# Arccos attention: splitting the unit vectors before they are spread, and doing ScalarE's passes for two units in a row

### Which function is being tuned?

```python
def _L3_attn_ref(x, w_qkv, b_qkv, w_out, b_out):   # x is the layer-normed residual, 2 x 256 x 128 per pass
    qkv = x @ w_qkv.T + b_qkv
    q, k, v = jnp.split(qkv, 3, axis=-1)
    to_heads = lambda t: t.reshape(B, S, NUM_HEADS, HEAD_DIM).transpose(0, 2, 1, 3)
    q = _l2norm(to_heads(q))
    k = _l2norm(to_heads(k))
    v = to_heads(v)
    cos = jnp.einsum('bhsd,bhtd->bhst', q, k)
    g_dist = jnp.arccos(jnp.clip(cos, -1.0 + EPS, 1.0 - EPS)) * SPHERE_RADIUS
    attn_score = (1.0 + g_dist / BANDWIDTH ** 0.5) ** (-D_INTRINSIC - ALPHA)
    n_r = jnp.sum(attn_score, axis=-1)
    n_c = jnp.sum(attn_score, axis=-2)
    k_tilde = (n_r ** (-A))[..., :, None] * attn_score * (n_c ** (-A))[..., None, :]
    probs = k_tilde / jnp.maximum(jnp.sum(k_tilde, axis=-1, keepdims=True), 1e-12)
    out = jnp.einsum('bhst,bhtd->bhsd', probs, v)
    out = out.transpose(0, 2, 1, 3).reshape(B, S, H)
    return out @ w_out.T + b_out
```

### What was edited?

The unit vectors of queries and keys are first split into a rounded high part and a low part (128 x 512 each) and then spread over the head groups by fp32r matmuls, as the other attentions do it; before, they were spread by fp32 matmuls and then split (128 x 2048). A unit takes other heads than before, and its PV products go to four groups of rows of two half banks in turn, in place of two groups of rows of two full banks. ScalarE does each of its six passes for units u and u + 1 in a row. The orders of steps for the loop and for the two backs are new on all three engines (ScalarE's are shown).

```diff
--- before.py
+++ after.py
@@ -64,7 +64,7 @@
 STAGES = {
     "masks": [("mask_q", P), ("before", P), ("ones", P)],
     "lora": [("scale", 6 * P), ("la", 6 * P), ("lb", 6 * P)],
-    "const": [("ident", P), ("blk8", P), ("esel", GROUPS * P), ("keep_k", P), ("mean", P), ("centre", P),
+    "const": [("ident", P), ("blk8", P), ("keep_k", P), ("mean", P), ("centre", P),
               ("den", HPG * P), ("dense", HPG * P), *((n, GROUPS * P) for n in SPLITS),
               ("max_rows", GROUPS), ("q_low", 1), ("q_sign", 1), ("k_low", 1), ("k_sign", 1), ("m_low", 1), ("m_sign", 1), ("w_low", 1), ("w_sign", 1), ("p_low", 1), ("p_sign", 1), ("expert_rows", EXPERTS),
               ("iota", SLOTS + 1), ("eps5", 1), ("eps6", 1), ("eps56", 1), ("half", 1), ("one", 1), ("ln1024", 1), ("lin_eps", 1)],
...
@@ -201,16 +199,15 @@
         2, 11, 2, 2, 2, 2, 5, 8, 4, 1, 6, 4, 1, 3, 2, 3, 2, 1, 2, 2, 4, 2, 2, 2, 2, 2, 2, 2, 2, 2, 1, 7,
     ),
     "both": (
-        1, 3, 2, 2, 2, 4, 3, 1, 1, 1, 1, 4, 2, 2, 2, 3, 2, 2, 2, 2, 3, 3, 2, 1, 2, 1, 19, 4, 2, 2, 3, 2, 2, 7,
-        1, 2, 1, 5, 1, 5, 1, 4, 1, 5, 3, 6, 2, 3, 2, 3, 4, 2, 1, 16, 2, 2, 11, 1, 2, 1, 3, 1, 2, 1, 2, 1, 3, 1,
-        2, 1, 2, 1, 2, 1, 3, 2, 2, 1, 2, 2, 2, 4, 2, 2, 2, 2, 2, 1, 2, 2, 5, 3, 5, 3, 1, 2, 3, 7, 4, 2, 2, 3, 2,
-        2, 6, 2, 2, 3, 1, 1,
+        1, 3, 2, 2, 2, 4, 3, 1, 1, 1, 1, 4, 2, 2, 2, 3, 2, 2, 2, 2, 3, 3, 2, 1, 2, 1, 12, 2, 2, 2, 2, 2, 3, 5,
+        2, 2, 3, 5, 2, 9, 1, 2, 1, 5, 1, 5, 1, 1, 1, 8, 3, 17, 2, 1, 3, 1, 3, 1, 1, 6, 2, 1, 2, 1, 2, 1, 2, 1,
+        14, 1, 12, 2, 2, 1, 2, 1, 2, 3, 2, 1, 2, 1, 2, 1, 2, 2, 11, 3, 3, 5, 2, 2, 2, 3, 2, 2, 4, 2, 2, 5, 4, 2,
+        1, 4,
     ),
     "backs": (
-        1, 1, 2, 2, 2, 2, 4, 4, 1, 1, 1, 1, 2, 1, 2, 1, 5, 2, 7, 2, 1, 3, 1, 9, 25, 2, 2, 2, 2, 2, 2, 2, 3, 5,
-        2, 2, 3, 5, 1, 5, 2, 2, 3, 2, 3, 5, 2, 2, 3, 3, 5, 1, 1, 2, 4, 3, 3, 3, 2, 10, 1, 5, 1, 3, 1, 2, 2, 1,
-        2, 1, 1, 1, 1, 1, 1, 3, 3, 1, 1, 1, 1, 1, 1, 3, 3, 1, 1, 1, 1, 1, 1, 3, 3, 6, 3, 3, 5, 5, 2, 2, 3, 3, 2,
-        2, 2, 2, 1, 3, 2, 2, 2, 2, 2, 3, 3, 1, 1,
+        1, 1, 2, 2, 2, 2, 4, 4, 1, 1, 1, 1, 2, 1, 2, 1, 5, 2, 7, 2, 1, 3, 1, 9, 22, 2, 3, 2, 2, 2, 4, 2, 3, 5,
+        2, 2, 3, 3, 1, 4, 5, 3, 3, 4, 2, 2, 3, 3, 5, 2, 3, 3, 4, 1, 1, 8, 1, 2, 1, 3, 1, 5, 1, 5, 1, 2, 1, 1, 2,
+        1, 1, 1, 3, 6, 1, 3, 1, 1, 4, 1, 2, 1, 5, 8, 3, 3, 12, 5, 2, 3, 5, 5, 2, 2, 4, 13,
     ),
...
@@ -737,21 +734,6 @@
                 dve.wait_ge(ps_sig.sem, ps_sig.at(turn, s, 4 if s == "linear" and ps_sig is h.k_ps else 3))
                 nc.vector.tensor_copy(into[:, 2:4, :], h.ps[:, 2:4, :]).then_inc(ready.sem, 1)
 
-        def split_queries_dve(dve, h, turn, s, src):
-            for c in range(2):
-                two = slice(2 * c, 2 * c + 2)
-                yield
-                dve.wait_ge(h.q_split.sem, h.q_split.at(turn, s, c + 1))
-                split_dve(dve, src[:, two, :], h.high[:, two, :], "q_low", h.q4r[:, two, :], h.q_ready)
-
-        def split_keys_dve(dve, h, turn, s, src):
-            for c in range(2):
-                two = slice(2 * c, 2 * c + 2)
-                yield
-                dve.wait_ge(h.k_split.sem, h.k_split.at(turn, s, c + 1))
-                split_dve(dve, src[:, two, :], h.high[:, two, :], "k_low", h.k4r[:, two, :], h.k_ready)
-
-
 
         def mset(m):
 
@@ -904,7 +886,7 @@
 
         def clear_ps(bank):
 
-            nc.tensor.matmul(bank, ident_bf[:], zero_bf[:].broadcast_to([P, TOK]), start=True, stop=False,
+            nc.tensor.matmul(bank, ident_bf[:], zero_bf[:].broadcast_to([P, bank.shape[-1]]), start=True, stop=False,
                              skip_group_check=True)
 
         def linear_pv_pe(pe, h, turn, s, e):
@@ -1225,6 +1207,10 @@
 
 
 
+        def pass_of(u, n):
+
+            return ARC_STEPS * (u - u % 2) + 2 * n + u % 2 + 1
+
         def arccos_pe(pe, h, turn, s):
             yield
             pe.wait_ge(*weights_of(s))
@@ -1237,18 +1223,15 @@
                 yield
                 pe.wait_ge(h.arc_sq.sem, h.arc_sq.at(turn, s, i + 1))
                 nc.tensor.matmul(h.ps[:, bank, :], C("blk8"), square[:], start=True, stop=True).then_inc(h.arc_norm_ps.sem, 1)
-            for i, unit in enumerate((h.y, h.z)):
-                yield
-                pe.wait_ge(h.arc_unit.sem, h.arc_unit.at(turn, s, i + 1))
+            for i, (split, tables) in enumerate(((h.q_split, ("q_of_high", "q_of_low")), (h.k_split, ("k_of_high", "k_of_low")))):
+                yield
+                pe.wait_ge(split.sem, split.at(turn, s, 2))
                 if i == 0:
                     pe.wait_ge(h.v_ready.sem, h.v_ready.at(turn, s))
                     pe.wait_ge(h.arc_floor.sem, h.arc_floor.at(turn, s, 2))
-                for g in range(GROUPS):
-                    if i == 1 and g % 2 == 0:
-                        pe.wait_ge(h.q_ready.sem, h.q_ready.at(turn, s, g // 2 + 1))
-                    last = nc.tensor.matmul(h.ps[:, g, :], C("esel")[:, g * P:(g + 1) * P], unit[:], start=True, stop=True)
-                    if g % 2:
-                        last.then_inc(h.head_ps.sem, 1)
+                else:
+                    pe.wait_ge(h.q_ready.sem, h.q_ready.at(turn, s, 2))
+                spread_pe(h, 2 * i, tables, h.head_ps)
             for u in range(UNITS):
                 if u > 1:
                     yield
@@ -1281,15 +1264,14 @@
 
             yield
             pe.wait_ge(h.vs_ready.sem, h.vs_ready.at(turn, s, u + 1))
-            for j in range(HPG):
-                if j % 2 == 0:
-                    clear_ps(h.ps[:, 2 + j // 2, :])
-                for kt in range(2):
-                    for g2 in range(2):
+            for g2 in range(2):
+                clear_ps(h.ps[:, 2 + g2, 0:SEQ])
+            for kt in range(2):
+                for g2 in range(2):
+                    for j in range(HPG):
                         w = ((kt * HPG + j) * 2 + g2) * SEQ
-                        last = nc.tensor.matmul(h.ps[rows(2 * (u % 2) + g2, V1), 2 + j // 2, j % 2 * SEQ:(j % 2 + 1) * SEQ],
-                                                h.vs[:, kt, HPG * g2 + j, :], h.cosines[:, u % 2, w:w + SEQ],
-                                                start=False, stop=(kt == 1), skip_group_check=True)
+                        last = nc.tensor.matmul(h.ps[rows(j, V1), 2 + g2, 0:SEQ], h.vs[:, kt, HPG * g2 + j, :],
+                                                h.cosines[:, u % 2, w:w + SEQ], start=False, stop=(kt == 1), skip_group_check=True)
             last.then_inc(h.pv_ps.sem, 1)
 
         def arccos_act(act, h, turn, s):
@@ -1311,35 +1293,37 @@
                 table(LN_EXP)
                 act.wait_ge(h.arc_ln.sem, h.arc_ln.at(turn, s, i + 1))
                 nc.scalar.activation(rn[:], rn[:], ACT.Exp, scale=-0.5, bias=C("ln1024")).then_inc(h.arc_rn.sem, 1)
-            for i, (sign, high) in enumerate((("q_sign", h.q_split), ("k_sign", h.k_split))):
-                yield
-                for c in range(2):
-                    two = slice(2 * c, 2 * c + 2)
-                    yield
-                    act.wait_ge(h.head_ps.sem, h.head_ps.at(turn, s, 2 * i + c + 1))
-                    high_act(act, h.ps[:, two, :], h.high[:, two, :], sign, high)
+            for i, (unit, split) in enumerate(((h.y, h.q_split), (h.z, h.k_split))):
+                yield
+                act.wait_ge(h.arc_unit.sem, h.arc_unit.at(turn, s, i + 1))
+                nc.scalar.activation(halves_of(h, 2 * i), unit[:], ACT.Copy).then_inc(split.sem, 1)
+            for i, (into, ready) in enumerate(((h.q4r, h.q_ready), (h.k4r, h.k_ready))):
+                yield
+                act.wait_ge(h.head_ps.sem, h.head_ps.at(turn, s, 2 * i + 1))
+                nc.scalar.activation(into[:, 0:2, :], h.ps[:, 0:2, :], ACT.Copy).then_inc(ready.sem, 1)
 
             steps = [(ACT.Ln, 0.5, "half", LN_EXP), (ACT.Tanh, -0.25, None, None), (ACT.Sqrt, 1.0, None, None),
                      (ACT.Arctan, 1.0, None, None), (ACT.Ln, 4.0, "one", LN_EXP), (ACT.Exp, GEO_POWER, None, LN_EXP)]
-            for u in range(UNITS):
-                cosines = h.cosines[:, u % 2, :]
+            for u0 in range(0, UNITS, 2):
                 for n, (func, scale, bias, in_table) in enumerate(steps):
-                    yield
-                    table(in_table)
-                    if n == 0:
-                        act.wait_ge(h.cos_ready.sem, h.cos_ready.at(turn, s, 2 * u + 2))
-                    else:
-                        act.wait_ge(h.arc_pass.sem, h.arc_pass.at(turn, s, ARC_STEPS * u + n))
-                    if bias is None:
-                        nc.scalar.activation(cosines, cosines, func, scale=scale).then_inc(h.arc_pass.sem, 1)
-                    else:
-                        nc.scalar.activation(cosines, cosines, func, scale=scale, bias=C(bias)).then_inc(h.arc_pass.sem, 1)
+                    for u in (u0, u0 + 1):
+                        cosines = h.cosines[:, u % 2, :]
```

(41 more changed lines are left out.)

### What did one profiled run look like?

One profiled execution on the slowest core, in us unless ns is written; L12 is line 12 of the kernel. 1 busy time (PEld: TensorE's weight loads), 2 busy tenths in 40 slices (PEclk: granted clock), 3 DMA queues, 4 the chain that ended last, 5 costly groups with the idle time before them and its releaser, 6 DMA issues.

```text
span 3629.4 us, 46902 instructions
## 1 busy us (share of the span) xinstructions
PE 2905.8 (80%) x18988; PEld 1641.4 (45%) x18988; DVE 1718.1 (47%) x2698; ACT 2082.6 (57%) x1973; POOL 3.6 (0%) x12
## 2 busy tenths in 40 slices
PE   7998899678996789967899678996789967898326
PEld 4756456243562445624456243562435624454102
DVE  5453754335543355433554335543355433564432
ACT  3442334964349643496434964349643496436994
POOL 0000000000000000000000000000000000000000
PEclk9996989668896688966889668896688966899668
DMA  3000000000000000000000000000000000000000
GB/s 128 1 1 1 19 1 1 1 0 7 1 1 1 0 7 1 1 1 0 7 1 1 1 0 7 1 1 1 0 4 1 1 1 0 4 1 1 0 0 6
DMA packets 4561, 19.67 MB, mean 5 GB/s; under 512 B 608, under 2 KB 864, under 8 KB 3808
## 3 DMA queue, kind: packets, MB, share of 16 engines
q1 hardware_dynamic: 4320, 16.37, 1.2%
HBM read 14.27 MB, written 2.10 MB: 5 GB/s over the span
## 4 chain that ended last, share of the span: by engine, by line
PE 54%; ACT 24%; issue 11%; DVE 11%; DMA 0%; DVEq 0%; ACTq 0%; SPq 0%
ACT back_cosines L1334 9%; ACT back_cosines L1336 5%; PE one_ps L1713 3%; ACT L1334 2%; PE two_ps L1013 2%; DVE front_negm L810 2%; PE one_ps L1177 2%; PE two_ps L554 2%; PE two_ps L682 2%; PE one_ps L774 2%; PE one_ps L873 2%; PE one_ps L1627 1%; PE two_ps L922 1%; PE one_ps L780 1%; PE one_ps L682 1%
## 5 line engine op out<-in xcount | busy, mean ns | idle before, releaser
L1334 ACT ACTIVATE back_cosines<-back_cosines 128x4096 f32<-128x4096 f32 x128 | 462.0, 3616 | 1.4
L947 ACT ACTIVATE front_scratch<-one_ps 128x1152 f32<-128x1152 f32 x168 | 171.9, 1023 | 144.7 <-PE one_ps L858 144.2
L1336 ACT ACTIVATE back_cosines<-back_cosines,wts 128x4096 f32<-128x4096 f32 x64 | 236.6, 3703 | 0.5
L1344 DVE TENSOR_REDUCE back_nsum<-back_cosines 128x8 f32<-128x2048 f32 x64 | 143.4, 2283 | 191.8 <-ACT back_cosines L1334 191.8
L693 ACT ACTIVATE back_cosines<-two_ps,wts 128x512 fp32r<-128x512 f32 (+1 forms) x91 | 74.3, 818 | 272.6 <-PE two_ps L922 204.5
L810 DVE TENSOR_REDUCE front_negm<-one_ps 128x8 f32<-128x1024 f32 (+1 forms) x168 | 199.8, 1216 | 43.4 <-PE one_ps L780 43.0
L847 PE MATMUL one_ps<-ident_bf,mask_q 128*128 128x256 bf16 x480 | 97.4, 313 | 95.5 <-ACT front_scratch L947 90.6
L1397 DVE TENSOR_SCALAR back_cosines<-two_ps 128x2048 f32<-128x2048 f32 x56 | 128.1, 2287 | 52.9 <-PE two_ps L1270 52.9
L1713 PE MATMUL one_ps<-front_xn,wts 128*128 128x512 f32 x252 | 133.3, 655 | 22.4 <-DVE front_scratch L1744 17.7
L697 DVE SCALAR_TENSOR_TENSOR front_split_parts<-one_ps,wts,front_scratch 128x512 fp32r<-128x512 f32 x56 | 41.9, 748 | 216.9 <-ACT front_scratch L693 216.9
L1290 PE MATMUL two_ps<-back_cosines,back_vs 128*9 128x256 f32 x896 | 141.2, 472 | 0.0
(11 more groups left out here) (652 smaller groups left out, 6309.7 us busy)
## 6 DMA issues: line engine op xcount, KB each, us to landing
wts<-w_dram SPq DMA_DIRECT2D x1, 4184.0 KB, 17.4
wts<-w_dram SPq DMA_DIRECT2D x1, 2159.0 KB, 7.5
front_xin<-x_dram SPq DMA_DIRECT2D x8, 256.0 KB, 4.4
out_dram<-back_z SPq DMA_DIRECT2D x8, 256.0 KB, 2.9
wts<-w_dram SPq DMA_DIRECT2D x1, 1736.5 KB, 21.2
wts<-w_dram SPq DMA_DIRECT2D x1, 1152.0 KB, 16.0
wts<-w_dram SPq DMA_DIRECT2D x3, 256.0 KB, 7.9
wts<-w_dram SPq DMA_DIRECT2D x1, 516.5 KB, 4.5
```

Of the source, the lines that this page charges most:

```text
L947: nc.scalar.activation(h.probs[:, e % 2, 0:n * HEADW].rearrange("p (k c) -> p k c", c=HEADW), h.ps[:, 0:n, 0:HEADW], ACT.Exp, scale=float( ...
L1334: nc.scalar.activation(cosines, cosines, func, scale=scale).then_inc(h.arc_pass.sem, 1)
L1336: nc.scalar.activation(cosines, cosines, func, scale=scale, bias=C(bias)).then_inc(h.arc_pass.sem, 1)
L1344: nc.vector.tensor_reduce(h.nsum[:, kt, :].rearrange("p (g2 j) -> p j g2", g2=2), h.cosines[:, u % 2, kt * 4 * TOK:(kt + 1) * 4 * TOK].rea ...
```

### How long did it take before?

| | before |
|---|---|
| median of 3 runs | 3631.32 us |
| the profiled execution | 3631.18 us |
| its span | 3629.4 us |
| TensorE busy | 2905.8 us (80%) |
| ScalarE busy | 2082.6 us (57%) |
| VectorE busy | 1718.1 us (47%) |
| mean granted TensorE clock | 0.817 |
| chain that ended last | PE 54%, ACT 24%, issue 11%, DVE 11% |

### Did it help?

The edit saved 2.7% of the run time.

The kernel after takes 3536.12 us, the median of four runs (3529.55 to 3545.63), beside 3632.8 us for the kernel before on the same chip: a ratio of 0.973 (95% interval 0.9691 to 0.9769), 96.7 us less. The profiled execution has a span of 3538.8 us.

What follows compares the result with a forecast made beforehand. ScalarE was taken to set the pace in the arccos stretch, busy 120.14 of 127.00 us. Loads 102 plus split 16 minus holes 16 gave about 100 us less: 3,530 us, range 3,460 to 3,595.

Steps and rivals of the forecast that it cites:

- main step: ScalarE's arccos stage: pairing units removes table loads of 1.28 us, 12.8 us per stage, 102 us in 8 stages.
- The count of loads: Per arccos stage, 6 of 12 loads at the passes and 4 of 8 LN-table loads go: 10 per stage.
- The gain of splitting first: Operand spread on TensorE, 7.3 us per stage for both, takes nearly half; splits shrink too: 2 us per stage, 16 us.
- The holes between the pairs: Units 2 and 3 wait for units 0 and 1: up to 25 us per stage, mostly filled; charged 2, 16 us total.
- The way to the other side: Holes between pairs stay unfilled, 25 us a stage against 15 gained: near 3,710 us; chance of slower by over 0.2%: 0.09.
- what the prediction put at nothing: New row groups of PV, with the smaller clears, are mostly hidden behind ScalarE; no time counted, nor any for new orders.

### Why was the prediction right, and which terms of it were off?

The prediction was 3,530 us and the time is 3536.12 us; the forecast of about 100 us less met 96.7. Its main step, fewer table loads on the engine that sets the pace, holds. Three of its terms were mis-sized, one thing that matters was not in it, and that the sum came out within 6 us is in part luck.

**Main cause, shown.** ScalarE sets the pace in the arccos stage (before, it is busy for 128.78 of the 129.5 us from the first pass to the end of the last), and pairing takes table loads out of it. With the passes put back to one unit after the other, and all else as changed, the kernel took 3624.81 us: under the new orders pairing is worth 88.7 us of the 96.7. That trace has 71 loads more than the changed kernel's (248 against 177), 91.1 us at 1.283 us each. Not all of the 88.7 us need be theirs: with exponentials in place of tanh, sqrt and arctan, so that the order of the passes changes no load, the paired kernel was still 17.0 us faster by the medians (3434.62 against 3451.6 us, intervals that overlap). So a load taken away by pairing gives back 1.0 to 1.25 us. The same exponentials in the kernel before took 140 loads out and gave 164.2 us, 1.17 us a load; in the changed kernel they took 72 out and gave 101.5 us, 1.41 us a load. The Trainium skill, page "ScalarE activation tables: per-element evaluation and per-set limits", section "What a function is on this engine", puts two functions of different sets one load of 1283 ns apart, and the rows here show that duration. The Trainium skill, page "ScalarE: Activation LUTs", section "What ACT_TABLE_LOAD costs", adds a drain of about 1380 ns to each switch, 2.66 us together; by that, 71 loads would be an estimated 189 us. The measurement, 88.7 us, decides for the shorter one, and in the timeline the next pass starts 1.29 us after the load does (1081.28 to 1082.57).

**The count of loads was too high.** The step said 10 loads less in each of 8 stages, 80 in all and 102 us. The traces have 68 fewer than before, 87.2 us. It multiplied what a stage of the loop shows. In the loop 12 went per stage, 72 in all. In the two last backs, whose arccos stages lie side by side, none went (32 loads before, 36 after): there the old orders already let the two halves share loads, 15 at the passes in place of 2 x 12.

**The gain of splitting first was mis-sized.** The step said 2 us per stage, 16 us. The spread itself shrank as foreseen: eight fp32r matmuls of one operand take 2.1 us at full clock in the changed kernel, and the fp32 spread 3.63 us before. But with the old spread and split put back into the changed kernel it took 3589.55 us, 53.4 us more, or 6.7 us per stage. The step added up busy times; what counts is the chain from the projections to the first pass, 21.2 us with the new split and 30.4 with the old one in one pass of the loop. In it the spread of the keys has to wait for the queries' split, and the wait is drawn out by work of the front that stands between in the engine's order: the keys' spread starts 8.6 us behind the queries' with the old split and 3.4 with the new one.

**The value of the split hangs on the order of steps, which the prediction left out.** With the new split and the new PV alone, under the old orders, the kernel took 3676.66 us, 1% slower than before (interval 0.6% to 1.4%): TensorE waited 2.11 us for the low part, its granted clock fell from 1.00 to 0.50, and the new spread took 3.8 us. The prediction charged nothing for either. The new orders then take 51.9 us off that, to the 3624.81 us of the unpaired kernel. Together split, PV and orders, without pairing, are worth 8 us (0.2%, interval 0 to 0.4%): they don't add up one by one, and it is pairing that carries the result. How much the new orders would give with the old split and the old passes wasn't tried. Pairing under the old orders deadlocks, so the new ones are a condition of it.

**The holes between the pairs were rightly seen and rightly dismissed, but overcharged.** The step said chains of 16 us, mostly filled by the front's exponentials, at a price of 16 us in all. One such hole is 16.4 us long in the trace; six exponentials and two roundings of the front fill 7.5 us of it, less than half. ScalarE's idle time in the whole loop stayed what it was, 1132 us against 1126. With all passes in one table, so that no load is at stake, the paired kernel was not slower than the unpaired one (3434.62 against 3451.6 us): the holes cost nothing. The way to the other side, 3,710 us with unfilled holes, is excluded for these orders.

**Where the gain lies.** It lies in the loop: 16.8 us per pass, 100.8 us in six, for 72 loads of 92.4 us and 106.8 us less of ScalarE in all. In the two last backs it is 2.8 us, although they have two of the eight stages, and no load goes there. The new orders alone would have cost loads in that tail: with the passes of one unit in a row it has 53 and takes 513.2 us, with the same split and PV under the old orders 32 and 496.8 us, and pairing brings it to 36 and 488.4 us (one profile of each).

So the good total came in part by luck, from terms that missed in opposite ways: 15 us too much for the loads, 37 too little for the split in these orders, and 16 charged for holes that cost nothing. Against them stands what the prediction put at nothing: if the parts added up, the new PV and the new orders would cost 45 us, as split, PV and orders together gave 8 and the split alone 53. No run separates the new PV from the new orders.

### What carries over to other kernels?

Where ScalarE sets the pace and its functions lie in different tables, do each function for two independent tiles in a row; a load of 1.28 us taken away gave back 1.0 to 1.4 us here, as long as idle time that ScalarE had anyway, and other work that fits the table then loaded, cover the hole between the pairs. Count loads in the trace, stage by stage, and not by multiplying one stage: where two streams already share loads, pairing takes none away. A cheaper preparation of operands is worth what the chain in front of the bottleneck's first instruction gets shorter, and in kernels that weave two streams in fixed orders that has to be judged together with the order: the same edit was worth 53 us in one order, and with the PV edit it cost 44 us by the medians in another.

### What did the runs show of the hardware that wasn't expected?

The head of the program, which is the same code in the kernel before and in its variant without table changes up to 400 us, came out in two forms. The stretch from 200 to 300 us, before and then that variant:

```profile
200.00:300.00 100.00, 94.37 (x925) 58.06 (x923) 48.97 (x72) 48.60 (x61) 0.00 (x0) 1.00 0.00 1
```

```profile
200.00:300.00 100.00, 96.28 (x807) 54.85 (x805) 41.48 (x58) 42.25 (x53) 0.00 (x0) 0.81 0.00 1
```

The granted clock is 1.00 in one and 0.81 in the other, and VectorE takes over the first back at 417.3 or at 430.9 us. Nothing in the code separates the two up to there, so the 13.6 us go with the clock; what tips it isn't shown. Of the eight traces of this study four have 417 us (before, old split, both variants of the changed code without table changes), three 430 to 431 us (after, new split and PV alone, before without table changes) and one lies between, at 426.9 us with a clock of 0.95, so this is not tied to one part of the change. The profile of after has the long form and that of before the short one; the medians of several runs are the better measure of the change.

A lighter matmul is not a faster one where TensorE is granted half its clock: eight fp32r spread matmuls, 0.43 us apart at 1.2 GHz, took as long as the fp32 spread of the same operand at full clock (3.8 against 3.63 us); 0.23 us apart at full clock, in the changed kernel, they take 2.1 us. The Trainium skill, page "TensorE: Matmul & The Clock Gate", part "The HAM clock gate", says that the throttled state is the default and that activity releases it. The rows agree: the clock was 1.00, fell while TensorE stood idle for 2.11 us ahead of the spread, and was 0.50 during it, and it stayed at 1.00 before, where there was no such wait. But no run here changed TensorE's activity alone.

PV products that go to four groups of rows in turn, in place of two, keep TensorE busy for 83.7 us in place of 141.2, for the same number of records.

Where two 128x4096 passes of ScalarE follow each other without a load, the second starts 3.51 us after the first if it works on another unit, and 3.65 us after it if it reads what the first wrote. In the changed kernel a pass over a pair with its load takes 8.43 us (1081.28 to 1089.71); two single passes with their loads take 2 x 4.93 us (1088.05 to 1092.98 with the passes of one unit in a row).
